# Residual and bias added by an identity product inside the projection's PSUM group

**Profiler page.** How to read it: one execution, slowest core, us unless ns; L and a number is a source line. 1 busy time by engine, 2 the same in 40 slices (tenths; PEclk the granted TensorE clock), 3 DMA queues, 4 the chain that set the end, 5 groups by cost and what they waited for, 6 DMA issues and landing times.

```text
span 229.4 us, 3901 instructions; the slowest of 8 cores (224.1 to 229.4 us)
## 1 busy us (share of the span) xinstructions
PE 212.5 (93%) x1520; PEld 169.0 (74%) x1520; DVE 124.5 (54%) x222; ACT 135.1 (59%) x260; POOL 74.6 (33%) x82
## 2 busy tenths in 40 slices
PE   8298969899999999999999997999699999999994
PEld 7295968678888788888878846898566666576684
DVE  3618774877766565642233477339776675750031
ACT  8026554577788785779947936457456645436432
POOL 5701054975324424214534633439800000000010
PEclk9769988999999999999999998599999999999999
DMA  5989940000000000000000000000000000000000
GB/s 115 300 217 324 291 144 0 3 1 3 3 0 0 0 0 3 0 0 3 0 1 0 0 3 0 1 3 0 0 0 3 3 0 3 0 1 3 0 3 11
DMA packets 3458, 8.28 MB, mean 36 GB/s; under 512 B 784, under 2 KB 1408, under 8 KB 3440
## 3 DMA queue, kind: packets, MB, share of 16 engines
q1 hardware_dynamic: 3440, 8.03, 12.0%
HBM read 7.97 MB, written 0.07 MB: 35 GB/s over the span
## 4 chain that ended last, share of the span: by engine, by line
PE 78%; DVE 14%; issue 2%; DMA 1%; ACT 1%; POOL 1%; SPq 0%; DVEq 0%; POOLq 0%
PE ps L596 8%; PE ps L501 7%; PE ps L589 6%; PE ps L654 5%; PE ps L586 4%; PE ps L634 4%; PE ps L587 4%; PE ps L636 4%; PE ps L635 4%; DVE pmax L520 4%; PE ps L331 3%; DVE norm L299 2%; PE ps L287 2%; DVE pmax L527 2%; PE ps L555 2%
## 5 line engine op out<-in xcount | busy, mean ns | idle before, releaser
L606 ACT ACTIVATE pT<-ps 125x448 f32<-125x448 f32 x80 | 43.1, 546 | 29.5 <-PE ps L596 27.7
L527 DVE TENSOR_REDUCE pmax<-ps 112x1 f32<-112x500 f32 (+1 forms) x66 | 43.3, 677 | 24.2 <-PE ps L501 24.2
L614 POOL TENSOR_TENSOR p_lo<-pT,p_hi 125x448 fp32r<-125x448 f32 x20 | 23.8, 1188 | 41.5 <-ACT p_hi L610 41.5
L309 POOL TENSOR_TENSOR rstd<-var,neg_half 128x1 f32<-128x1 f32 x6 | 3.3, 558 | 81.5 <-DVE var L295 81.5
L610 ACT CAST p_hi<-pT 125x448 fp32r<-125x448 f32 x48 | 27.3, 569 | 1.4
L501 PE MATMUL ps<-c_hi,q_hi 99*112 99x500 f32 (+1 forms) x66 | 25.5, 400 | 0.8
L614 DVE TENSOR_TENSOR p_lo<-pT,p_hi 125x448 fp32r<-125x448 f32 x28 | 18.2, 651 | 12.1 <-ACT p_hi L610 11.7
L589 PE MATMUL ps<-qk_hi,k_hl 128*125 128x448 f32 x48 | 20.1, 422 | 0.0
L586 PE MATMUL ps<-q_lo,c_hi 96*125 96x448 f32 x48 | 18.3, 380 | 0.0
L596 PE MATMUL ps<-q_hi,c_hi 97*125 97x448 f32 x48 | 17.7, 369 | 0.3 <-DVE q_hi L566 0.3
L596 PE MATMUL ps<-q_lo,c_hi 99*125 99x448 f32 x48 | 17.7, 369 | 0.1
(11 more groups left out here) (190 smaller groups left out, 422.6 us busy)
## 6 DMA issues: line engine op xcount, KB each, us to landing
ctxa<-in_ctx SPq DMA_DIRECT2D x2, 594.0 KB, 11.3
full<-in_full SPq DMA_DIRECT2D x1, 631.0 KB, 15.2
sa_wq<-in_sa_wq SPq DMA_DIRECT2D x1, 512.0 KB, 5.2
sa_wk<-in_sa_wk SPq DMA_DIRECT2D x1, 512.0 KB, 6.0
sa_wv<-in_sa_wv SPq DMA_DIRECT2D x1, 512.0 KB, 7.4
sa_wo<-in_sa_wo SPq DMA_DIRECT2D x1, 512.0 KB, 10.4
ca_wq<-in_ca_wq SPq DMA_DIRECT2D x1, 512.0 KB, 14.0
ca_wo<-in_ca_wo SPq DMA_DIRECT2D x1, 512.0 KB, 16.3
```

Of the source, the lines that this page charges most:

```text
L527: dve.tensor_reduce(pmax[0:w, u % B, t, i % NB:i % NB + 1], ps[0:w, g % 2, 0:BLK], AX.X, ALU.max).then_inc(sem(n + ".free"), 1)
L606: act.activation(pT[g % (DEPTH, PAIR_DEPTH)[layer]][:, :], ps[0:KP, 2 + g % 3, 0:HS], ACT.Exp, scale=scale).then_inc(sem(n + ".p"), 1)
L614: eng.tensor_tensor(p_lo[g % DEPTH][:, :], pT[g % DEPTH][:, :], p_hi[g % DEPTH][:, :].bitcast(F32), ALU.subtract).then_inc(sem("ca0" + sig ...
```

**Timings so far.**

| what | value |
|---|---|
| measured, median of 3 | 230.18 us (230.16 to 231.72) |
| the profiled execution, its own time | 231.18 us |
| its span, slowest core | 229.4 us (cores 224.1 to 229.4) |
| granted TensorE clock of the cores | 0.963 to 1.000 |
| PE busy | 212.5 us (93%) |
| VectorE busy | 124.5 us (54%) |
| ScalarE busy | 135.1 us (59%) |
| GpSimd busy | 74.6 us (33%) |
| chain that ended last, by engine | PE 78%, DVE 14%, issue 2% |

**Computes.**

```python
# block 0
h = _layernorm(x, ln1_g, ln1_b)
x = _attention(h, h, sa_wq, sa_wk, sa_wv, sa_wo, sa_bo) + x          # out @ wo + bo, then + x
h = _layernorm(x, ln2_g, ln2_b)
x = _attention(h, cond_emb, ca_wq, ca_wk, ca_wv, ca_wo, ca_bo) + x
h = _layernorm(x, ln3_g, ln3_b)
p = h @ ff_w1 + ff_b1
a, gate = (p[..., :D_FF], p[..., D_FF:])
x = a * jax.nn.gelu(gate, approximate=False) @ ff_w2 + ff_b2 + x
# block 1
h = _layernorm(x, ln1_w, ln1_b)
...
x = x + sa @ proj_w + proj_b
h = _layernorm(x, ln2_w, ln2_b)
...
x = x + ca @ out_w + out_b
h = _layernorm(x, ln3_w, ln3_b)
h = jax.nn.gelu(h @ mlp1_w + mlp1_b, approximate=False)
x = x + h @ mlp2_w + mlp2_b
```

**Modification.** The projections of the first five parts get one more product: the identity times xb, added into the same PSUM bank. VectorE's residual addition goes; the statistics and the normalising read the bank, and a copy of the bank into x is issued between the variance and the wait for the power. GpSimd's next xb waits for that copy. The sixth part, at the end, is left as it was.

```diff
+        def ln_dve(dve, n, g, b_, bank=7, meanwhile=(), src=None):
+            tokens_ = x[:, :] if src is None else ps[:, src, 0:D]
+            dve.bn_stats(stats[:, :], tokens_).then_inc(sem(n + ".stat"), 1)
...
             dve.tensor_scalar(var[:, :], mv[:, 1:2], EPS, None, ALU.add).then_inc(sem(n + ".var"), 1)
+            if src is not None:
+                dve.tensor_copy(x[:, :], tokens_).then_inc(sem("x_copied"), 1)
             for b, k in meanwhile[:1]:
                 context_dve(dve, b, k)
             dve.wait_ge(*upto(n + ".rstd", 1))
-            dve.tensor_scalar(norm[:, :], x[:, :], mv[:, 0:1], rstd[:, :], ALU.subtract, ALU.mult
+            dve.tensor_scalar(norm[:, :], tokens_, mv[:, 0:1], rstd[:, :], ALU.subtract, ALU.mult
...
+        def biased_pool(pool, n, row, ln=None):
+            if ln is not None:
+                pool.wait_ge(*upto("x_copied", ln))
             pool.tensor_tensor(xb[:, :], x[:, :], rows[:, row, :], ALU.add).then_inc(sem(n + ".xb"), 1)
+        def residual_pe(pe, n, bank, first):
+            pe.wait_ge(*upto(n + ".xb", 1))
+            pe.matmul(ps[:, bank, 0:D], ident[:, :], xb[:, :], start=first, stop=False)
...
 # project0_pe, after the fourth of eight products
+                if m == 3:
+                    residual_pe(pe, "sa0", 2, False)
 # project_cross0_pe, after the first of eight products
+                if m == 0:
+                    residual_pe(pe, "ca0", 5, False)
 # ff_pe, after the first of four products
+                if layer == 0 and m == 0:
+                    residual_pe(pe, "ff0", 0, False)
 # project_cross1_pe; project1_pe has the same with bank 5 and proj_w
             keep_clock_pe(pe, 4, 2)
+            residual_pe(pe, "ca1", 3, True)
             pe.wait_ge(*upto("ca1.aT", 1))
-            pe.matmul(ps[:, 3, 0:D], aT[:, PAIRS - 1, :], out_w[:, :], start=True, stop=True)
+            pe.matmul(ps[:, 3, 0:D], aT[:, PAIRS - 1, :], out_w[:, :], start=False, stop=True)
...
 # VectorE, five times
-            residual_dve(dve, "sa0", 2, "sa0.proj")
-            ln_dve(dve, "ln1", v(0, "ln2_g"), v(0, "ln2_b"), meanwhile=((1, 0), (1, 1)))
+            dve.wait_ge(*upto("sa0.proj", 1))
+            ln_dve(dve, "ln1", v(0, "ln2_g"), v(0, "ln2_b"), meanwhile=((1, 0), (1, 1)), src=2)
```

More of the change, by code:

```diff
@@ L112 @@
            "qm": 0, "qs": 0, "qk": 0, "ql": 0, "c_lo": 0},
-    "ff": {"h": 2 * FB, "g": FB, "u": FB},
+    "ff": {"h": 2 * FB, "g": FB, "u": FB, "x": 0},
 }
@@ L287, in keep_clock_pe @@
                 pe.matmul(ps[:, bank, 0:128], idle[:, :], idle[:, :], start=True, stop=True)
-        def ln_dve(dve, n, g, b_, bank=7, meanwhile=()):
-            dve.bn_stats(stats[:, :], x[:, :]).then_inc(sem(n + ".stat"), 1)
+        def ln_dve(dve, n, g, b_, bank=7, meanwhile=(), src=None):
+            tokens_ = x[:, :] if src is None else ps[:, src, 0:D]
+            dve.bn_stats(stats[:, :], tokens_).then_inc(sem(n + ".stat"), 1)
             dve.wait_ge(*upto(n + ".stat", 1))
@@ L313, in ln_pe @@
             pe.transpose(ps[:, bank, 0:128], norm[:, :], ident[:, :]).then_inc(sem(n + ".T"), 1)
-        def biased_pool(pool, n, row):
+        def biased_pool(pool, n, row, ln=None):
+            if ln is not None:
+                pool.wait_ge(*upto("x_copied", ln))
             pool.tensor_tensor(xb[:, :], x[:, :], rows[:, row, :], ALU.add).then_inc(sem(n + ".xb"), 1)
+        def residual_pe(pe, n, bank, first):
+            pe.wait_ge(*upto(n + ".xb", 1))
+            pe.matmul(ps[:, bank, 0:D], ident[:, :], xb[:, :], start=first, stop=False)
         def residual_dve(dve, n, bank, done):
@@ L750, in project_cross1_pe @@
             keep_clock_pe(pe, 4, 2)
+            residual_pe(pe, "ca1", 3, True)
             pe.wait_ge(*upto("ca1.aT", 1))
-            pe.matmul(ps[:, 3, 0:D], aT[:, PAIRS - 1, :], out_w[:, :], start=True, stop=True).then_inc(sem("ca1.proj"), 1)
+            pe.matmul(ps[:, 3, 0:D], aT[:, PAIRS - 1, :], out_w[:, :], start=False, stop=True).then_inc(sem("ca1.proj"), 1)
         def headsT1_dve(dve):
@@ L1161, in penalties_pe @@
             pe.wait_ge(*upto("pen_s", 1))
-            pe.wait_ge(*upto("ff0.x", 1))
+            pe.wait_ge(*upto("x_copied", 3))
             pe.wait_ge(*upto("vals.done", 1))
@@ L1244, in project1_pe @@
             keep_clock_pe(pe, 3, 2)
+            residual_pe(pe, "sa1", 5, True)
             pe.wait_ge(*upto("sa1.aT", 1))
-            pe.matmul(ps[:, 5, 0:D], aT[:, PAIRS - 1, :], proj_w[:, :], start=True, stop=True).then_inc(sem("sa1.proj"), 1)
+            pe.matmul(ps[:, 5, 0:D], aT[:, PAIRS - 1, :], proj_w[:, :], start=False, stop=True).then_inc(sem("sa1.proj"), 1)
         def penalties_pool(pool):
@@ L1287, in _ @@
             ln_pool(pool, "ln1")
-            biased_pool(pool, "ca0", 1)
+            biased_pool(pool, "ca0", 1, 1)
             rows_lo_pool(pool, 0)
@@ L1297, in _ @@
             ln_pool(pool, "ln2")
-            biased_pool(pool, "ff0", 2)
+            biased_pool(pool, "ff0", 2, 2)
             for i in range(3):
@@ L1301, in _ @@
             ln_pool(pool, "ln3")
-            biased_pool(pool, "sa1", 3)
+            biased_pool(pool, "sa1", 3, 3)
             for i in (3, 4):
@@ L1307, in _ @@
             ln_pool(pool, "ln4")
-            biased_pool(pool, "ca1", 4)
+            biased_pool(pool, "ca1", 4, 4)
             masked_query1_pool(pool, 0)
@@ L1320, in _ @@
             ln_pool(pool, "ln5")
-            biased_pool(pool, "ff1", 5)
+            biased_pool(pool, "ff1", 5, 5)
         @block.scalar
@@ L1430, in _ @@
             cross_dve(dve, 0)
-            residual_dve(dve, "ca0", 5, "ca0.proj")
-            ln_dve(dve, "ln2", v(0, "ln3_g"), v(0, "ln3_b"), 6)
+            dve.wait_ge(*upto("ca0.proj", 1))
+            ln_dve(dve, "ln2", v(0, "ln3_g"), v(0, "ln3_b"), 6, src=5)
             ff0_dve(dve)
-            residual_dve(dve, "ff0", 0, "ff0.proj")
-            ln_dve(dve, "ln3", v(1, "ln1_w"), v(1, "ln1_b"), 1)
+            dve.wait_ge(*upto("ff0.proj", 1))
+            ln_dve(dve, "ln3", v(1, "ln1_w"), v(1, "ln1_b"), 1, src=0)
             dve.wait_ge(*upto("layer1_in", LAYER1))
@@ L1445, in _ @@
             heads1_dve(dve)
-            residual_dve(dve, "sa1", 5, "sa1.proj")
-            ln_dve(dve, "ln4", v(1, "ln2_w"), v(1, "ln2_b"))
+            dve.wait_ge(*upto("sa1.proj", 1))
+            ln_dve(dve, "ln4", v(1, "ln2_w"), v(1, "ln2_b"), src=5)
             first_query1_dve(dve)
@@ L1452, in _ @@
             cross_dve(dve, 1)
-            residual_dve(dve, "ca1", 3, "ca1.proj")
-            ln_dve(dve, "ln5", v(1, "ln3_w"), v(1, "ln3_b"))
+            dve.wait_ge(*upto("ca1.proj", 1))
+            ln_dve(dve, "ln5", v(1, "ln3_w"), v(1, "ln3_b"), src=3)
             residual_dve(dve, "ff1", 0, "ff1.proj")
```

**Forecast.** The prediction took the kernel as bound by TensorE nearly throughout (busy 93% of the span). Gains and losses at the five layer norms summed to zero within 0.2 us, giving 230.1 us, range 229.2 to 231.4 us.

**After the run.** New time over old: 0.9836, so faster.

| | before | after |
|---|---|---|
| measured, median of 6 | 230.72 us (230.05 to 231.72) | 226.61 us (226.33 to 227.29) |
| ratio, 95% interval | 1 | 0.9836 (0.9801 to 0.987) |
| the profiled execution, its own time | 231.18 us | 226.40 us |
| spans of the 8 cores | 224.1 to 229.4 us | 221.9 to 224.6 us |
| PE busy, slowest core | 212.5 us | 209.2 us |

The change is 1.6% faster, and outside the predicted range.

A forecast was written before the change was run, and what follows sets the result against it.

The forecast's parts named there:

- half speed only as a risk, near 146 us: Shifted waits lengthen the half-speed stretch there, adding 2 to 3 us, giving 232.8 us; slower by over 1%: chance 0.07.
- Layer norm 4: Block 1's self attention: chain goes straight into the keys' products, shorter norm brings nothing, identity product costs; loss 0.35 us.
- The identity products: Added on TensorE at five places: 0.24 us each at full clock, 0.43 us where products already run slowly.
- layer norm 5: Block 1's cross attention: 0.32 us saved less the identity product, 0.22 us or so; gain 0.1 us.
- The copy of x: At the first norm, delays the normalising by about 0.25 us; with identity product 0.24 against 0.32 us, 0.15 us lost.
- 0.32 us per addition removed: VectorE's residual addition leaves the chain five times: 0.29 us and about 0.03 us to the next instruction.
- layer norm 2: Block 0's cross attention: 0.32 us comes back, identity product costs up to 0.24 us where TensorE is full; gain 0.1 us.
- layer norm 3: Block 0's feed-forward: 0.32 us of TensorE's 0.33 us wait comes back, identity product hidden; gain 0.3 us.
- The identity product in the feed-forward projection: In block 0, hides where TensorE waits for the gates, so no cost was set against the 0.3 us gain.

**Why the prediction was wrong.**

The forecast was 230.1 us, no change, from shorter waits and dearer products that cancel. It came to 226.61 us, 4.1 us faster than before. The larger part, 2.3 us as what the path leaves over, is TensorE's clock, which had no term in the sum; it hangs on TensorE's wait at the first of the five layer norms. The path got shorter by 1.8 us where the sum came to nothing; that alone would have given about 228.9 us, already below the range.

**The main cause was not in the sum: TensorE's clock behind layer norm 1** (the first of the five, ahead of the first cross attention). In the profile of the kernel before, four of eight cores ran the queries' products behind that norm partly at 1.2 GHz (granted clock 0.72 to 0.75 from 30 to 36 us), and a core that did lost 1.5 us there. Before it fell, TensorE had waited 1.22 us for the normalising and, behind one transpose, another 0.51 us for its result. In the changed kernel the first wait is 0.93 us and none of eight cores falls. Four idle products put into that wait, with everything else as before, left 0.32 us of it: the kernel took 227.8 us against 231.1 us (ratio 0.9866, 0.9815 to 0.9917), and no core was at half speed there. With the change at the first layer norm alone the kernel took 226.97 us, again with no core at half speed. With the change at the other four alone it took 227.42 to 231.41 us, with four of eight cores at half speed again.

Over the profiles of all eight kernels, 11 of 24 cores fell there where the wait was 1.22 us (4, 4 and 3 of eight), and none of 40 where it was 0.97 us or less. Nothing was run between 0.97 and 1.22 us. The moment of the wait matters too, but does not decide alone. With the wait at 1.22 us, all eight cores whose transpose behind it started 31.33 to 32.01 us into their span fell, none of twelve with a start from 30.19 to 31.08 us, three of three from 29.34 to 29.90 us, and not the one at 29.04 us. With the shorter waits, nine cores had this start between 31.36 and 32.35 us, and none fell.

The slowest of eight cores sets the time, so a stretch that hits some cores in nearly every execution is paid in nearly every execution. In 18 executions of the kernel before that were run beside the experiments, 64 of 144 cores had a mean granted clock of 0.970 or less; of the changed kernel 1 of 48, with the wait filled 0 of 16, with the first place alone 0 of 32, with the other four alone 6 of 32. The forecast knew half speed only as a risk, near 146 us and in the other direction.

By the Trainium skill, "TensorE: Matmul & The Clock Gate", "What's actually happening", the clock is set by how busy TensorE has been lately and is full only after activity. The traces here agree: four idle products of 0.22 us, which compute nothing, kept the clock.

**Layer norm 4 was read from a half-speed stretch.** The forecast said that there the chain goes from the projection straight into the keys' products on TensorE, so a shorter norm brings nothing and the identity product costs (0.35 us lost). That came from the slowest core, which ran at half speed there (0.42 us per product). At full clock TensorE waits 0.33 us for this norm too, and 0.35 us is gained: 0.7 us off.

**The identity products were priced at a product's length each.** The forecast took about 1.05 us for the four that were not to hide. Five such products on zeros, put into the kernel before at the same places, cost 0.5 us at full clock, and nothing that the times show (ratio 0.9989, 0.9952 to 1.0026). At the last layer norm and at the fourth, the product runs while TensorE waits for VectorE's copy of the transposed heads. So layer norm 5 gained 0.43 us where 0.1 us was forecast.

**The copy of x was to delay the first normalising** (with the identity product and against the addition removed, 0.15 us lost). Wrong in sign: the copy lies in a time in which VectorE waited for ScalarE's cast of the context anyway, and the transpose came 0.29 us sooner relative to the work before it. Less the identity product's 0.22 us, the place gained 0.07 us.

**What held.** 0.32 us per addition removed is right. With the normalising 0.06 us shorter it is 0.38 us, which is what layer norm 2 gained up to its transpose; layer norm 3 gained 0.33 us. The identity product in the feed-forward projection hides behind the gates as forecast. Layer norm 2's net is 0.15 us (0.38 less 0.23 us for its identity product), where 0.1 us was forecast.

**A gain that no term had:** 0.42 us near 44 us, where cross attention's first scores wait for VectorE's row of negated maxima. It is told in the last section.

Path 1.8 us, read at full clock, and 2.3 us, what is left, for the clock make the 4.1 us. The parts do not add up (by the ratios the first place alone 4.0 us, the other four 2.4 us): the slowest core is another one each time, and other half-speed stretches remain, at the start and near 157 us, where two of eight cores of the changed kernel still fall (0.79 from 156 to 164 us).

Open: why filling the wait gave 3.1 us when the stretch costs a core 1.5 us. The slowest core of the profile before had a mean clock of 0.963 and was 5.3 us behind one at 1.000, so it fell at other places too, at the start and near 146 us; with the wait filled the lowest clock of each execution was 0.977. Whether the later falls hang on the first was not tried, and the profiles leave it undecided. In the kernel before, the four cores that fell behind layer norm 1 all fell again after 138 us, and one of the other four did. With the other four places changed, four fell behind layer norm 1 and none fell again.

**What to carry to other kernels.**

Before summing shares of a microsecond, compare the cores of one execution. Here the slowest core was 5.3 us behind one at full clock, and that difference held more of what could be won than the path did. A TensorE wait like the 1.22 us one here, ahead of a dense stretch, deserves a trial with idle products or with a shorter chain. A product placed where TensorE waits for a copy of its own operand cost nothing that could be read here. Read a stage from a core at full clock, since one at half speed hides waits that the others have.

**What was not expected of the hardware.**

- **Normalising from PSUM was quicker than from SBUF.** 0.41 us against 0.47 us, at all five places and on every core. From SBUF it began 0.07 us behind GpSimd's addition of 0.45 us and ended about 0.09 us behind that addition's end, each time; at the start of the kernel, beside GpSimd's memsets, the SBUF form took 3.6 us. The Trainium skill, "VectorE: DVE Perf Modes", "Why PSUM operands drop a tier", has float32 with a PSUM operand in the slower mode; here the PSUM form is the quicker one with GpSimd at work beside it, and the measurement decides. That GpSimd's work held up the SBUF form was not tested by itself.
- **One instruction more on VectorE made a later one start 0.41 us later.** VectorE's first cast of the row of negated maxima (256 elements) started 0.89 to 0.91 us behind the transposes that it waits for in every kernel in which VectorE's work at the first layer norm was as before, and 0.48 us in those in which it was changed. With one extra copy in the changed kernel, 15 us ahead of that point, it started 0.89 us behind again (first scores 1.56 us behind the transposes, against 1.15 us). The extra copy writes a tile that nobody reads and signals nobody, so no data and no semaphore differ. It would fit a dependence on how many instructions stand ahead in VectorE's stream; that was not shown further, and the mechanism is open.
- **The half-speed stretch came on some cores and not on others** that ran the same instructions with the same waits: four of eight before, three of eight with products on zeros added. Which ones it hit went with the moment at which the wait came: with the wait at 1.22 us, all eight cores fell whose transpose behind it started 31.33 to 32.01 us into their span, and none of twelve with a start from 30.19 to 31.08 us. A single core, or a single execution, would not have shown it.
